# Expert stage, last stretch: first addition of the returned rows on GpSimd, scaling of the norm on the scalar engine

## The diff under test

The first addition of a page moves from the vector engine to GpSimd, which issues the store of page g - 2 behind the addition of page g. The scaling moves from the vector engine to the scalar engine, as four activations with a scale and an offset for each partition; the offset, minus mean times reciprocal root, is one small instruction on the vector engine for each page. The order of the other instructions and the buffers stay.

```diff
--- before.py
+++ after.py
@@ -833,6 +833,7 @@
         first_added = sem("first_added")
         stored = ph.stored
         norms = [Norm(ph, f"norm{u}", consts[:, 0:1]) for u in range(2)]
+        offset, centred = [sb(f"offset{u}", [S, GB]) for u in range(2)], sem("centred")
         SHIFTED, GAP, CHOSEN, GATED = 1, 3, 6, 10
         block = ph.block()
         pairs = [(ident[:, :], t_in["ident"]), (wg[:, :], t_in["gate_W"]), (consts[:, :], consts_in)]
@@ -956,10 +957,13 @@
                     pool.indirect_dma_start(returned,
                                             bass.IndirectOffsetOnAxis(ap=xt[m % 4][:, j, D:D + 1].bitcast(U32), axis=0),
                                             y[m % 2][:, j, :], None).then_inc(sent[m % 4], 16)
-            for g in range(NG):
-                u = g % 2
-                pool.wait_ge(norms[u].normed, (g // 2 + 1) * GB)
-                pool.dma_start(x_out[g, :, :, :], xout(g)).then_inc(stored[u], 16)
+            for g in range(NG + 2):
+                if g < NG:
+                    pool.wait_ge(back_loaded[g % 4], 32 * (g // 4 + 1))
+                    nc.gpsimd.tensor_tensor(acc_buf(g), acc_buf(g), rows_buf(g)[:, :, 0:D], ALU.add).then_inc(first_added, 1)
+                if g >= 2:
+                    pool.wait_ge(norms[g % 2].normed, (g // 2) * GB)
+                    pool.dma_start(x_out[g - 2, :, :, :], xout(g - 2)).then_inc(stored[g % 2], 16)
             for u in range(2):
                 pool.wait_ge(stored[u], 16 * (NG // 2))
 
@@ -1140,8 +1144,17 @@
             high_hidden(NM * FC - 1)
             act_out(act, NPAIR - 1)
             nc.scalar.preload_act_table_set(LN_EXP)
-            for g in range(NG):
-                norms[g % 2].act_rstd(nc, act, g // 2)
+            for g in range(NG + 1):
+                if g < NG:
+                    norms[g % 2].act_rstd(nc, act, g // 2)
+                if g:
+                    h, u = g - 1, (g - 1) % 2
+                    act.wait_ge(centred, g)
+                    if h >= 2:
+                        act.wait_ge(stored[u], 16 * (h // 2))
+                    for b in range(GB):
+                        nc.scalar.activation(xout(h)[:, b, :], sum_buf(h)[:, b, :], ACT.Identity, scale=norms[u].rstd[:, b:b + 1],
+                                             bias=offset[u][:, b:b + 1]).then_inc(norms[u].normed, 1)
 
         @block.vector
         def _(dve):
@@ -1284,8 +1297,6 @@
             for g in range(NG + 1):
                 if g < NG:
                     norm, n, two = norms[g % 2], g // 2, rows_buf(g)
-                    dve.wait_ge(back_loaded[g % 4], 32 * (g // 4 + 1))
-                    nc.vector.tensor_tensor(acc_buf(g), acc_buf(g), two[:, :, 0:D], ALU.add).then_inc(first_added, 1)
                     dve.wait_ge(first_added, g + 1)
                     if n:
                         dve.wait_ge(norm.normed, n * GB)
@@ -1293,10 +1304,10 @@
                     dve.wait_ge(norm.summed, n + 1)
                     norm.dve_stats(nc, dve, n, sum_buf(g))
                 if g:
-                    norm, n, u = norms[(g - 1) % 2], (g - 1) // 2, (g - 1) % 2
-                    if n:
-                        dve.wait_ge(stored[u], 16 * n)
-                    norm.dve_scale(nc, dve, n, xout(g - 1), sum_buf(g - 1))
+                    norm, u = norms[(g - 1) % 2], (g - 1) % 2
+                    dve.wait_ge(norm.rstd_done, (g - 1) // 2 + 1)
+                    nc.vector.scalar_tensor_tensor(out=offset[u][:, :], in0=norm.mv[:, :, 0], scalar=-1.0, in1=norm.rstd[:, :],
+                                                   op0=ALU.mult, op1=ALU.mult).then_inc(centred, 1)
 
 
 def phase_attention(nc, x_in, x_out, w_q, w_k, w_v, w_out, ident_in, consts_in):
```

## The program it belongs to

```python
def _layernorm(x, axis=-1, eps=1e-05):
    m = jnp.mean(x, axis=axis, keepdims=True)
    v = jnp.var(x, axis=axis, keepdims=True)
    return (x - m) / jnp.sqrt(v + eps)

# _L0_ffn_ref
    logits = (flat @ gate_W.T).astype(jnp.float32)
    probs = jax.nn.softmax(logits, axis=-1)
    top_v, top_i = jax.lax.top_k(probs, K)          # K = 2
    ...
    routed = jnp.einsum('te,etd->td', gates, out_e).reshape(b, s, d)
    ...
    return alpha * shared + (1.0 - alpha) * routed

    x = _layernorm(x + _L0_ffn_ref(x, ...), axis=-1)
```

## The kernel as it stood

| what | value |
|---|---|
| time, median of 3 runs (lowest to highest) | 4227.33 us (4223.33 to 4234.06) |
| the profiled execution's own time | 4214.86 us |
| its span in the trace | 4213.3 us |
| busy in the span: TensorE, VectorE, ScalarE, GpSimd | 80%, 77%, 66%, 37% |
| last stretch: first of its additions, issue of its last store | 1434.86 us, 1495.04 us |
| idle of the vector engine in it ahead of the first addition | 17.42 us |
| first matmul of the next stage | 1509.56 us |

### Profiler output for the unedited kernel

One profiled execution on the slowest core, in us unless ns is written; L12 is line 12 of the kernel. 1 busy time (PEld: TensorE's weight loads), 2 busy tenths in 40 slices (PEclk: granted clock), 3 DMA queues, 4 the chain that ended last, 5 costly groups with the idle time before them and its releaser, 6 DMA issues. The chain is left out here.

```text
span 4213.3 us, 89821 instructions
## 1 busy us (share of the span) xinstructions
PE 3362.7 (80%) x27732; PEld 2442.5 (58%) x27732; DVE 3259.4 (77%) x8462; ACT 2801.4 (66%) x5728; POOL 1548.8 (37%) x1929
## 2 busy tenths in 40 slices
PE   6768888777799456888886858888878788888878
PEld 3446666654688345666664536666655456666644
DVE  7879988775566655999996968888865488888856
ACT  6757777654466333667665758888865488888845
POOL 0024444347444311333332324444432144444433
PEclk8879999879899788888888979999999899999999
DMA  4110100133222422232222210000001100000021
GB/s 144 60 36 30 31 24 25 57 107 113 61 59 57 158 99 87 92 99 91 88 92 68 73 54 16 21 17 22 20 25 45 54 14 20 20 17 22 13 75 57
DMA packets 137944, 238.39 MB, mean 57 GB/s; under 512 B 20778, under 2 KB 73172, under 8 KB 137556
## 3 DMA queue, kind: packets, MB, share of 16 engines
q1 hardware_dynamic: 113476, 157.51, 12.2%
q0 software_dynamic: 24064, 68.32, 4.4%
q10 hardware_dynamic: 176, 9.58, 0.7%
HBM read 171.25 MB, written 73.68 MB: 58 GB/s over the span
## 5 line engine op out<-in xcount | busy, mean ns | idle before, releaser
L502 POOL TENSOR_TENSOR cross_halves<-cross_P,cross_halves 128x308 f16<-128x308 f32 x512 | 401.6, 784 | 716.1 <-DVE cross_halves L699 716.1
L644 ACT ACTIVATE cross_PT<-cross_pT 77x1024 f16<-77x1024 f16 x512 | 518.8, 1013 | 123.9 <-PE cross_pT L556 118.7
L546 PE MATMUL cross_pS<-cross_Km,cross_qT 128*128 128x308 f32 x1024 | 416.7, 492 | 76.0 <-DVE cross_shifted L692 42.6
L1748 POOL TENSOR_TENSOR window_P<-window_P,window_rec 128x512 f32<-128x512 f32 x256 | 265.8, 1038 | 570.6 <-DVE window_rec L1941 570.6
L556 PEld LDWEIGHTS cross_pT<-cross_identh,cross_halves 128*77 128x77 f16 x4096 | 309.9, 125 | 186.0 <-POOL cross_halves L502 85.1
L649 ACT ACTIVATE cross_P<-cross_shifted,cross_consts 128x308 f32<-128x308 f32 x512 | 279.3, 545 | 155.6 <-DVE cross_shifted L692 155.1
L1756 POOL TENSOR_TENSOR window_rot<-window_A,window_B 128x512 f32<-128x512 f32 x256 | 326.2, 1274 | 131.6 <-DVE window_B L1928 131.6
L1868 ACT ACTIVATE window_P<-window_pS,window_bias,window_rn 128x128 f32<-128x128 f32 x1024 | 370.7, 467 | 5.8 <-DVE window_bias L1974 2.9
L556 PE MATMUL cross_pT<-cross_identh,cross_halves 128*77 128x128 f16 x4096 | 344.5, 232 | 25.7 <-POOL cross_halves L502 25.1
L669 DVE TENSOR_SCALAR cross_Km<-cross_kT,cross_mask 128x308 f32<-128x308 f32 x512 | 271.6, 572 | 34.7 <-ACT cross_kT L619 34.7
L1807 PE MATMUL window_pS<-window_kTm,window_qT 128*128 128x256 f32 x1024 | 266.9, 384 | 0.0
(11 more groups left out here) (327 smaller groups left out, 10466.3 us busy)
## 6 DMA issues: line engine op xcount, KB each, us to landing
cross_bias<-in_bias SPq DMA_DIRECT2D x64, 616.0 KB, 3.8
geglu_x<-tokens SPq DMA_DIRECT2D x48, 256.0 KB, 2.7
expert_slots<-in_empty_slots ACTq DMA_DIRECT2D x1, 9360.0 KB, 32.3
moe_xt<-expert_slots SPq DMA_DIRECT2D x36, 260.0 KB, 3.1
cross_x<-tokens SPq DMA_DIRECT2D x32, 256.0 KB, 2.8
cross_xr<-tokens SPq DMA_DIRECT2D x32, 256.0 KB, 2.7
moe_X<-expert_rows SPq DMA_DIRECT2D x16, 512.0 KB, 4.1
ffn_x<-tokens SPq DMA_DIRECT2D x32, 256.0 KB, 2.7
```

The lines of the kernel that those rows point to most:

```text
L502: nc.gpsimd.tensor_tensor(halves[i][:, 1, :, :], P[i][:, :, :], halves[i][:, 0, :, :], ALU.subtract).then_inc(low_done, 1)
L546: nc.tensor.matmul(pS[q % 2][:, :, :], qT[w][:, b * S:(b + 1) * S], Km[w][:, QH * q:QH * q + QH, b * S2:(b + 1) * S2], start=True, stop=Tr ...
L644: nc.scalar.activation(PT[1 - i][:, :, :, :], pT[1 - i][:, :, :, :], ACT.Copy).then_inc(pt_copied, 1)
L1748: nc.gpsimd.tensor_tensor(P[i][:, h, :], P[i][:, h, :], rec[:, h].unsqueeze(2).to_broadcast([S, 4, S]), ALU.mult).then_inc(p_normed, 1)
```

## A guess before measuring

The prediction took the vector engine to bound the stretch before, and a ring of vector and scalar engine after. Its terms, +3.5, about +0.5 and about +0.8 us, made about +5 us in all: 4232 us, range 4220 to 4243.

## On the chip

The kernel needs nearly the same time, 0.38% more.

| | before | after |
|---|---|---|
| median (8 runs each) | 4225.28 us | 4242.32 us |
| lowest to highest | 4221.45 to 4234.06 us | 4234.79 to 4248.97 us |
| the profiled execution's own time | 4214.86 us | 4241.08 us |
| its span | 4213.3 us | 4239.5 us |
| issue of the stretch's first load to the next stage's first matmul | 1430.51 to 1509.56: 79.05 us | 1431.06 to 1520.90: 89.84 us |

The kernel became slower, by a ratio of 1.0038 with a 95% interval of 1.0026 to 1.0050: 17 us between the medians, 11 to 21 us by the interval. The two profiled executions differ by more, 26.2 us of span; the profiled one of before was faster than every other run of before, so the difference of these two spans is not the effect of the change.

What follows compares the result with a forecast made beforehand.

Steps and rivals of the forecast that it cites:

- the ring: Expert stage's last stretch: second addition waits for scaling of page g-2, behind page g-1's root; 3.96 us a page.
- The likeliest case, given 0.87: Whole kernel: time within 0.3% of before, chance 0.87.
- the case that had been given 0.08: Whole kernel: slower by over 0.3%, chance 0.08.
- The vector engine bounds the stretch before: Changed stretch before the change: vector engine repeats the second addition every 3.71 us without a gap.
- The 1.72 us taken off the vector engine: First addition (0.72 us) and four scalings (1.00 us) of each page leave the vector engine in the stretch.
- The rival that the vector engine would keep a period of 2.2 us: Stretch: looser waits, 14 pages gain 1.5 us each, ending at about 4206 us; faster by over 0.3% had chance 0.05.
- The ring's term for four scalings, 1.22 us: Scalar engine, each page: three scalings at 0.283 us and a last of 0.37, 1.22 us together.
- The other terms: Each page: addition to aggregation's start 1.70 us, from there to Exp's end 0.94, two hand-overs about 0.1.
- 0.25 us more in each of 14 turns, +3.5 us: Stretch: a page takes 3.96 us, 0.25 more than before, 14 times: +3.5 us.
- GpSimd's slower addition costs only on the first page, +0.5 us: Stretch: GpSimd's addition, 1.27 us in another stage, runs ahead, so costs only about 0.5 us on the first page.
- +0.8 us at the end: Stretch's end: two pages are scaled in a row behind the last Exp, about +0.8 us.

## Review

### Why the prediction was right on the ring and wrong on its size

The change made the kernel 17 us slower by two causes. In the last stretch of the expert stage, where the norm of 16 pages of four sequences is worked out, the vector and the scalar engine now wait for each other once a page: a page takes 4.29 us where it took 3.71, and the stretch 89.84 us where it took 79.05. And the shorter program of the vector engine moved a loop of the second cross-attention stage, which the diff doesn't touch, to a place where the stage takes 630.2 us where it took 620.5. The forecast had the first cause and not the second.

The time fell inside the forecast range, just below its upper end (4242.32 us in 4220 to 4243), but the forecast of about +5 us was 12 us short. That it fell inside is luck: the stretch cost twice what was forecast, and the second cause wasn't in the sum at all. The likeliest case, given 0.87, was no change within 0.3%; the ratio came out at 1.0038 (1.0026 to 1.0050), slower, and most of its interval lies in the case that had been given 0.08.

- **The vector engine bounds the stretch before: right.** A page took 3.71 us there with no gap.
- **The 1.72 us taken off the vector engine bring nothing, since a ring forms (a circle of waits in which each of two engines stands still while the other works): right, and the main cause of what the change does in its own stretch.** With two buffers for the sums, the second addition of page g waits for the scaling of page g-2, and that stands in the scalar engine's program behind the root of page g-1. After the change the period is 4.29 us, with 2.16 us of waiting on the vector engine and 2.22 on the scalar engine. With the scaling alone moved the period was 4.29 us too; with a third sum buffer and nothing cheaper it fell to 3.34 and the stretch from 89.84 to 76.5 us. The rival that the vector engine would keep a period of 2.2 us did not come.
- **The ring's term for four scalings, 1.22 us: mis-sized.** It measured 1.63 us. It was priced by the scaling of the experts' results, 372 ns, which has one per-partition operand; this one has two, scale and offset, and takes 478 ns. With the offset left out it took 386 ns, four took 1.26 us, and the stretch shortened to 83.2 us. One signal in place of four left it at 1.63 us. The other terms held nearly: addition and statistics 1.70 us as forecast, and from there to the start of the scaling 0.86 us where 0.94 stood. The Trainium skill, page "ScalarE: Activation LUTs", section "What ACT_TABLE_LOAD costs", says that an ACTIVATE takes 186 ns plus 0.833 ns an element and about 93 ns for each pointer operand; an estimate by that page is 479 ns with two operands and 386 with one at 128 elements, and the traces agree (478 and 386).
- **0.25 us more in each of 14 turns, +3.5 us: mis-sized by the same term.** From the second page to the last the 14 turns cost 8.0 us more (60.37 for 52.36), 0.57 each.
- **GpSimd's slower addition costs only on the first page, +0.5 us: right.** Its first addition takes 1.26 us for 0.69, and the first page came 0.55 us later. The second page came another 0.65 us later in this profile, behind a wait for its rows; it varies from profile to profile, as three other kernels with the same instructions there took 2.02 to 2.22 us for the step that took 3.34 here and 2.69 before the change.
- **+0.8 us at the end: mis-sized by the same term.** It was 1.6 us: eight scalings in a row take 3.17 us, where the forecast's price makes 2.44. All this makes 10.8 us in the stretch, twice what was forecast; in two other kernels with the same ring and the same prices the stretch took 88.7 and 89.0 us.
- **That nothing outside the stretch would change: not said, but taken for granted, and wrong.** The second cross-attention stage took 630.2 us for 620.5. Its groups run in a loop on each engine; in the changed kernel the vector engine has 7.2 us of waits for "issue" there (waits that no engine and no transfer of data explains), and 40 packets of instructions are brought on queue q14 for 13. With 78 small instructions put in ahead, so that the later program stands where it stood, the stage took 621.6 us with 14 packets and no such wait, and the kernel 4228.13 us, a ratio of 1.0012 (1.0003 to 1.0021) where the change has 1.0038.

In the profiles both causes are of like size, 10.8 us in the stretch and 9.7 us in the later stage. Their sum of 20.5 us lies within the 11 to 21 us that the runs give, and above the 17 us between the medians. In every kernel measured more than once this sum, from one profile each, lies above the medians' difference: 20.1 for 19.7 us with the scaling alone moved, 2.6 for 0.0 with the addition alone, 6.3 for 0.8 with the third sum buffer, 11.1 for 5.7 with the program put back. What makes up these few microseconds stays open. The later stage explains why the move of the addition alone, which shortens the stretch by 7.4 us, left the kernel's time as it was (ratio 1.0000, 0.9990 to 1.0010).

Why the place matters is argued, not shown by a run of its own. The vector engine's loop of that stage has 345 instructions. In the two kernels with 13 or 14 packets it stands at 3078 to 3423, counted from the start of the compiled program; in the six with 38 to 40 it begins at 3062 or earlier. The Trainium skill, page "Runtime: NRT & Kernel Launch", section "Instruction fetch mechanics", says that instructions are brought in blocks of 256, that most engines hold two blocks, and that a taken branch to a place outside them waits for a fetch. By that page, if the blocks are counted from the start of the program, 3078 to 3423 lies in two blocks (3072 to 3583), while a loop that begins at 3062 or at 3000 also touches the block below 3072 and so needs three. The packets of all eight kernels agree with it, with the addition alone moved as the sharpest case, where 16 instructions fewer were enough; no other loop of this engine behind the change has more than 256 instructions (the next longest has 233). No run places the loop in steps across 3072.

### What to carry to other kernels

Before work is moved to an idle engine, write down the ring that the buffers close: which instruction has to wait for the moved one, how many pages back, and what stands ahead of the moved one in its new engine's program. If the sum of the durations once around that ring is longer than the period now, the move loses, however idle the engine is; another buffer loosens it, as the stretch of 76.5 us instead of 89.84 with a third sum buffer shows, until the next limit (3.34 us a page there). Price each moved instruction by one of the same form, its per-partition operands included. In a program with loops, compare also the stages behind the change: waits for "issue" and more instruction packets in a stage that the diff doesn't touch point to a loop that has moved to a bad place, and this hid a gain of 7.4 us here as easily as it doubled a loss. The waits alone don't tell it: two later stages of this kernel have 15.3 us of such waits on the vector engine before the change and 16.0 after it, and take 383 us together in both.

### What was not expected of the hardware

- Taking 16 instructions out of the vector engine's program cost a later loop of unchanged code 10.0 us (630.5 for 620.5 us), with single waits for "issue" such as 3.58 us in its trace; adding 78 others to the changed kernel's took the cost away (621.6 us).
- A second per-partition operand costs 92 ns in an activation of 128x128 elements (478 for 386 ns), a quarter more; a signal on each of four scalings in place of one on the last costs nothing that shows (1.63 us both ways).
- GpSimd's addition of 128x512 elements took 1.09 to 1.28 us beside a working vector engine, and the vector engine's own addition stayed at 0.69 us.
